# Decoder with routed experts on one core: work among the first tiles and in the final normalisations spread over other engines

### What does this kernel compute?

```python
logits = jnp.einsum('bsd,ed->bse', tgt, Wr) + br
top_v, top_i = jax.lax.top_k(logits, 2)
top_w = jax.nn.softmax(top_v, axis=-1)
router_w = jnp.sum(one_hot(top_i, 8) * top_w[..., None], axis=-2)
h = jax.nn.relu(jnp.einsum('bsd,efd->bsef', tgt, W1) + b1)
o = jnp.einsum('bsef,edf->bsed', h, W2) + b2
tgt2 = jnp.einsum('bsed,bse->bsd', o, router_w)
y = _layer_norm(tgt + tgt2, gamma, beta)      # the expert layer's own norm
x = _layernorm(x + y, axis=-1)                # the decoder's last norm, x = tgt
```

### What does the change do?

- Steps. `POOL_SPLITS` goes from 4 to 5: POOL makes expert 4's low halves, after its last scatter into `slots`, and ACT scales expert 4's raw weights first. ACT's `split_high(1, 4)` goes behind `attended_inv_std(7)`. DVE's six remaining splits (experts 5 to 7) start at n = 3 instead of n = 4. `expert_of_tile` moves from n = 2 to n = 1, `tile_map` from n = 3 to n = 2. Tiles 5 to 7 are copied by ACT, not DVE (`XT` = 5). The three `plus_beta` among the tiles come before the first tile.
- GpSimd's order: the third pause goes, and `low_rows(6)` is made ahead of `scatter(5, 1)` instead of behind it.
- After the steps. x2 is added quarter by quarter inside `returns`, and the first two `returns` come ahead of PE's waits for pair 7 and for beta. For the first two quarters ACT normalises the sum (scale and bias, out of PSUM into SBUF), with a bias that DVE makes (`first_bias`), and POOL multiplies by gamma. The order of DVE's, ACT's and SP's work changes with it.
- One semaphore is used twice instead of two once (`s_pat`).

```diff
@@ -63,7 +63,9 @@
 XB = 3
 RAW = 5
 HEAD = 4
-POOL_SPLITS = 4
+POOL_SPLITS = 5
+XT = 5
+ACT_NORMED = 2
...
-            for n, w in enumerate((slice(XP, PAIRS), slice(0, 2), slice(2, 4), slice(4, 6), slice(6, XP))):
-                if 1 <= n < 4:
-                    sp_.wait_ge(f_out, n)
-                else:
-                    sp_.wait_ge(f_outv, 2 if n else 1)
+            for w, done, count in ((slice(0, 2), f_out, 1), (slice(2, 4), f_out, 2), (slice(XP, PAIRS), f_outv, 1),
+                                   (slice(6, XP), f_outv, 2), (slice(4, 6), f_out, 3)):
+                sp_.wait_ge(done, count)
                 sp_.dma_start(out[:, w, :], x1[:, w, :]).then_inc(s_store, 16)
...
                 if t >= 2:
-                    pe.wait_ge(t_xv, min(t - 1, E))
-                if t - 2 >= E:
+                    pe.wait_ge(t_xv, min(t - 1, XT))
+                if t - 2 >= XT:
...
 
             def returns(q):
                 w = slice(2 * q, min(2 * q + 2, XP))
+                added(SUM_AT[q], x2[:, w, :], start=True)
                 pe.wait_ge(g_ld[q], 16)
                 added(SUM_AT[q], got[:, w, 0, :])
                 added(SUM_AT[q], got[:, w, 1, :], stop=True).then_inc(f_y, 1)
@@ -837,21 +840,19 @@
                 pe.wait_ge(f_scaled, q + 1)
                 added(NORM_AT[q], acc[:, w, :], stop=True).then_inc(f_sum, 1)
 
+            returns(0)
+            returns(1)
             pe.wait_ge(t_hl, len(SEQUENCE))
-            pe.wait_ge(t_acc, E)
             pe.wait_ge(m_x2b, PAIRS)
-            for q in range(4):
-                added(SUM_AT[q], x2[:, 2 * q:min(2 * q + 2, XP), :], start=True)
-            returns(0)
             with_beta(0)
-            returns(1)
-            with_beta(1)
             returns(2)
             with_x2(0)
+            pe.wait_ge(t_acc, E)
+            with_beta(1)
+            returns(3)
+            with_x2(1)
             with_beta(2)
-            returns(3)
             with_beta(3)
-            with_x2(1)
             with_x2(2)
             with_x2(3)
 
@@ -1121,7 +1122,6 @@
             turned_copy(PAIRS - 1)
             route_weights(2)
             high_rows(PAIRS - 3)
-            split_high(1, RAW - 1)
             turned_sum(PAIRS - 2)
             route_weights(3)
             attended_inv_std(PAIRS - 2)
             route_weights(4)
             attended_inv_std(PAIRS - 1)
+            split_high(1, RAW - 1)
             act.wait_ge(a_x2t, PAIRS)
             nc.scalar.copy(x7[:, 0, :], bank[:, TURN_BANK, 384:384 + PT]).then_inc(t_x7h, 1)
...
-                if HEAD <= n + 2 < HEAD + TILES and SEQUENCE[n + 2][1] >= E:
+                if HEAD <= n + 2 < HEAD + TILES and SEQUENCE[n + 2][1] >= XT:
                     turned_tile(SEQUENCE[n + 2][1])
...
+            def first_norm(q):
+                act.wait_ge(f_bias, q + 1)
+                for j in (2 * q, 2 * q + 1):
+                    ins = nc.scalar.activation(acc[:, j, :], bank[0:PT, SUM_AT[q], (j % 2) * D:(j % 2 + 1) * D],
+                                               ACT.Identity, bias=nmr1[:, j:j + 1], scale=rstd[:, j:j + 1])
+                ins.then_inc(f_norm1, 1)
+
             def final_norm(q):
-                act.wait_ge(f_bias, q + 1)
...
             final_inv_std(0, False)
+            final_inv_std(1, False)
+            first_norm(0)
+            final_inv_std(2, False)
             final_inv_std(0, True)
-            final_inv_std(1, False)
-            final_inv_std(2, False)
+            first_norm(1)
+            final_inv_std(3, False)
             final_inv_std(1, True)
-            final_inv_std(3, False)
             final_norm(0)
+            final_inv_std(2, True)
             final_inv_std(4, False)
-            final_inv_std(2, True)
             final_norm(1)
             final_inv_std(3, True)
             final_inv_std(4, True)
             final_norm(2)
...
             for n in range(len(SEQUENCE)):
-                if HEAD - 2 <= n < HEAD + E - 2:
+                if HEAD - 2 <= n < HEAD + XT - 2:
                     turned_tile(n + 2 - HEAD)
                 if n + 1 < len(SEQUENCE):
                     hidden_low(n + 1)
                 if SEQUENCE[n][0] == "pair":
                     pair_out(n)
                 if n == 1:
-                    scanned = count_extras()
+                    summed_tiles = expert_of_tile(count_extras())
                 if n == 2:
-                    summed_tiles = expert_of_tile(scanned)
-                if n == 3:
                     tile_map(summed_tiles)
-                if 2 <= n < 4:
-                    split_low(n - 2, RAW - 1)
-                if 4 <= n < 10:
-                    split_low(n % 2, RAW + (n - 4) // 2)
+                if 3 <= n < 9:
+                    split_low((n - 3) % 2, RAW + (n - 3) // 2)
                 if 5 <= n < 5 + EXTRA:
                     expert_of_extra(n - 5)
...
-            def last_pair():
+            def last_centred():
 
                 j = XP
                 dve.wait_ge(t_acc, E)
-                dve.wait_ge(m_x2b, PAIRS)
                 moments(0, lambda j: acc[:, j, :], f_var)
                 dve.wait_ge(f_var, 1)
-                a = own.mark(V.scalar_tensor_tensor(acc[:, j, :], acc[:, j, :], mv[:, j, 0:1], par("gamma", PT),
-                                                    ALU.subtract, ALU.mult))
-                own.need(a)
+                return own.mark(V.scalar_tensor_tensor(acc[:, j, :], acc[:, j, :], mv[:, j, 0:1], par("gamma", PT),
+                                                       ALU.subtract, ALU.mult))
+
+            def last_summed(centred_):
+
+                j = XP
                 dve.wait_ge(f_rstd, 1)
-                a = own.mark(V.scalar_tensor_tensor(acc[:, j, :], acc[:, j, :], rstd[:, j:j + 1], x2b[:, j, :],
-                                                    ALU.mult, ALU.add))
-                own.need(a)
-                moments(0, lambda j: acc[:, j, :], f_var2)
+                dve.wait_ge(m_x2b, PAIRS)
+                own.need(centred_)
+                return own.mark(V.scalar_tensor_tensor(acc[:, j, :], acc[:, j, :], rstd[:, j:j + 1], x2b[:, j, :],
+                                                       ALU.mult, ALU.add))
 
             def returned(q):
 
                 dve.wait_ge(f_y, q + 1)
                 moments(q + 1, returned_at, f_var)
+
+            def centred(q):
+
                 dve.wait_ge(f_var, q + 2)
                 for j in range(2 * q, min(2 * q + 2, XP)):
                     ins = V.scalar_tensor_tensor(acc[:, j, :], returned_at(j), mv[:, j, 0:1], par("gamma", PT),
                                                  ALU.subtract, ALU.mult)
                 ins.then_inc(f_cent, 1)
 
+            def first_bias(q):
+
+                w = slice(2 * q, 2 * q + 2)
+                dve.wait_ge(f_rstd, q + 2)
+                V.scalar_tensor_tensor(nmr1[:, w], mv[:, w, 0], -1.0, rstd[:, w], ALU.mult, ALU.mult).then_inc(f_bias, 1)
+
             def summed(q):
                 dve.wait_ge(f_sum, q + 1)
                 moments(q + 1, normed_at, f_var2)
-            last_pair()
+            centred_last = last_centred()
             returned(0)
-            vector_final(0)
+            summed_last = last_summed(centred_last)
+            first_bias(0)
             returned(1)
+            own.need(summed_last)
+            moments(0, lambda j: acc[:, j, :], f_var2)
+            first_bias(1)
+            returned(2)
+            centred(2)
             summed(0)
-            returned(2)
             final_bias(0)
             summed(1)
             returned(3)
+            centred(3)
+            summed(2)
             final_bias(1)
-            summed(2)
+            vector_final(0)
             summed(3)
             final_bias(2)
             vector_final(4)
...
             scatter(5, 0)
-            pause(2)
+            low_rows(6)
             scatter(5, 1)
-            low_rows(6)
             second_weights(4)
             scatter(6, 0)
             scatter(6, 1)
+            split_low(0, 4)
+            split_low(1, 4)
+            for i in range(PAIRS - 3, PAIRS):
+                plus_beta(i)
...
                                      ).then_inc(t_sc[t % OB], 16)
-                if 2 <= t < 5:
-                    plus_beta(PAIRS - 5 + t)
 
             def scaled(q):
                 w = slice(2 * q, min(2 * q + 2, XP))
-                pool.wait_ge(f_cent, q + 1)
-                pool.wait_ge(f_rstd, q + 2)
-                G.tensor_tensor(acc[:, w, :], acc[:, w, :], rstd[:, w].unsqueeze(2)
-                                .broadcast_to([PT, w.stop - w.start, D]), ALU.mult).then_inc(f_scaled, 1)
+                if q < ACT_NORMED:
+                    pool.wait_ge(f_norm1, q + 1)
+                    by = par("gamma", PT).unsqueeze(1).broadcast_to([PT, w.stop - w.start, D])
+                else:
+                    pool.wait_ge(f_cent, q - ACT_NORMED + 1)
```

(29 more changed lines are left out.)

### What does the profiler show before the change?

How to read it: one execution, slowest core, us unless ns; L and a number is a source line. 1 busy time by engine, 2 the same in 40 slices (tenths; PEclk the granted TensorE clock), 3 DMA queues, 4 the chain that set the end, 5 groups by cost and what they waited for, 6 DMA issues and landing times.

```text
span 192.8 us, 4890 instructions
## 1 busy us (share of the span) xinstructions
PE 175.0 (91%) x1767; PEld 127.2 (66%) x1767; DVE 148.7 (77%) x383; ACT 117.2 (61%) x257; POOL 64.4 (33%) x83
## 2 busy tenths in 40 slices
PE   7999999978899899999999999797897999998950
PEld 6655454563453395674855797596897999998730
DVE  2669999989989988765767777567987889746782
ACT  2189979922646536687687874354564777642364
POOL 5000000000023400049588687630167555550130
PEclk9999999999999999999999999999999999999995
DMA  5999999994799439999767910114033201004102
GB/s 139 335 237 306 241 315 236 390 405 162 192 341 372 123 94 330 300 260 341 196 223 240 338 46 24 36 29 100 16 87 87 73 28 29 27 0 137 47 24 60
DMA packets 13355, 33.58 MB, mean 174 GB/s; under 512 B 2151, under 2 KB 5547, under 8 KB 13331
## 3 DMA queue, kind: packets, MB, share of 16 engines
q1 hardware_dynamic: 12212, 31.65, 54.6%
q0 software_dynamic: 1120, 1.62, 2.9%
HBM read 27.87 MB, written 5.80 MB: 175 GB/s over the span
## 4 chain that ended last, share of the span: by engine, by line
PE 68%; DVE 15%; issue 5%; ACT 4%; POOL 3%; DMA 2%; POOLq 0%; DVEq 0%; ACTq 0%
PE bank L496 9%; PE bank L801 8%; PE bank L551 8%; PE bank L784 7%; PE bank L576 7%; PE bank L506 5%; PE bank L563 4%; PE bank L515 3%; PE bank L824 3%; PE bank L484 3%; PE bank L782 3%; DVE ph L1549 3%; POOL slots L1861 2%; DVE home L1309 2%; DVE neg_max L1440 1%
## 5 line engine op out<-in xcount | busy, mean ns | idle before, releaser
L1948 POOL DMA_INDIRECT ret<-ctx_slot,ctxT_slot x21 | 20.2, 962 | 23.5 <-ACT ctx_slot L1155 13.5
L1142 ACT ACTIVATE ctx_slot<-bank 128x448 f16<-128x448 f32 x29 | 15.7, 543 | 17.0 <-PE bank L784 17.0
L1681 DVE SCALAR_TENSOR_TENSOR ctx_slot<-bank,ctx_slot 128x448 f16<-128x448 f32 x29 | 18.0, 622 | 9.2 <-ACT ctx_slot L1142 8.6
L551 PE MATMUL bank<-ctxT_slot,w_conv 97*64 97x500 f32 x96 | 21.8, 590 | 0.1
L1865 POOL TENSOR_TENSOR home<-home 128x896 f32<-128x896 f32 x1 | 2.1, 2081 | 53.4 <-ACT home L924 53.4
L496 PE MATMUL bank<-xpad,w_conv 128*128 128x448 f32 x48 | 18.2, 537 | 0.0
L1440 DVE TENSOR_REDUCE neg_max<-bank 120x1 f32<-120x1500 f32 x8 | 13.7, 1716 | 3.8 <-PE bank L551 3.8
L1309 DVE TENSOR_TENSOR_SCAN home<-reset,home 128x896 f32<-128x896 f32 x8 | 15.8, 2008 | 0.0
L1861 POOL DMA_INDIRECT slots<-mix,slot_i x14 | 13.4, 958 | 6.0 <-issue 3.8
L782 PE MATMUL bank<-half_sb,b_hl 128*128 128x112 f16 x64 | 12.8, 213 | 2.8 <-DVE home L1697 2.5
L576 PE MATMUL bank<-ctx_slot,ph 125*64 125x96 f32 x336 | 15.4, 248 | 0.0
(11 more groups left out here) (227 smaller groups left out, 433.2 us busy)
## 6 DMA issues: line engine op xcount, KB each, us to landing
ctx_slot<-ctx SPq DMA_DIRECT2D x16, 576.0 KB, 6.0
ctxT_slot<-ctx_T SPq DMA_DIRECT2D x16, 562.5 KB, 8.3
w_raw<-w SPq DMA_DIRECT2D x16, 256.0 KB, 7.0
slots<-w_raw SPq DMA_DIRECT2D x4, 796.2 KB, 24.9
ctxT_slot<-slots SPq DMA_DIRECT2D x21, 56.9 KB, 1.8
convw_sb<-conv_w SPq DMA_DIRECT2D x3, 256.0 KB, 5.6
ctxT_slot<-ret SPq DMA_DIRECT2D x3, 224.0 KB, 3.3
small_sb<-small SPq DMA_DIRECT2D x1, 522.5 KB, 8.2
```

The costliest lines, as they stand in the source:

```text
L551: mm = pe.matmul(bank[j * GAP:j * GAP + rows, n, 0:SN], qk_all[:, at:at + rows], ctxT_slot[:, s, j, n * SN:(n + 1) * SN], start=True, stop ...
L1681: V.scalar_tensor_tensor(hl[:, n % 3, :, 0:cols], bank[:, n % 3, 0:FC * TS].rearrange("p (f t) -> p f t", f=FC) [:, :, 0:cols], 0.0, hh[:, ...
L1948: G.indirect_dma_start(ret[:], bass.IndirectOffsetOnAxis(ap=xs_u[:, t, D + 1:D + 2], axis=0), out_st[:, t % OB, :], None, bounds_check=2 * ...
```

### How fast was the old version?

| what | value |
|---|---|
| median of three runs | 195.3 us (194.76 to 197.42) |
| the profiled execution | 194.64 us |
| its span in the trace | 192.8 us |
| PE, share of the span busy | 91% |
| DVE | 77% |
| ACT | 61% |
| POOL | 33% |

### Faster or slower?

Change in run time: -1.1%.

The changed kernel takes 192.57 us (median of four runs, 192.37 to 193.84) against 195.03 us for the kernel before in the same comparison: a ratio of 0.989, 95% interval 0.986 to 0.993. A second comparison beside the experiments gave 0.988 (0.983 to 0.994). So it is faster by 1.1%, clear of noise but within the 2% border.

The account below looks back on a forecast made before the run. PE bounds the steps, then DVE's queue and hops between four engines; scatters 0.3, steps 2.8 and end 1.3 sum to 4.4 us, taking the profiled execution from 194.64 to 190.2, median 190.9, range 189.2 to 193.4.

Parts of the forecast that it names:

- The three stops: PE's stops behind DVE's queue between tiles 0 and 8: all go, 2.97 us, of which 2.8 us was counted.
- POOL's moved splits are hidden: Before the first tile: POOL's splits and beta additions, 4.1 us at most from 127.1 to 131.2, cost nothing.
- rival A: Before the first tile: POOL's splits hold DVE up, PE's first tile some 2 us late, 192.9 us; chance 6%.
- The page: At 127 to 130 us: by the skill's shared-port rule POOL's moved splits would not meet DVE; sum unchanged.
- The close fit: First tiles: expert search and tile 0's copy end at 132.31, PE wants it at 132.38; 0.15 us of stops kept.
- The scatters: POOL's way to its last scatter, without the third pause: first tile arrives 0.3 us earlier, bounds nothing and 0.36.
- ACT's scalings: Two scalings of 0.61 us on ACT, in the attention stage and before 124.69: they fit gaps and cost nothing.
- After the steps: From the last expert matmul to the span's end: 14.4 us instead of 15.7, a gain of 1.3 us.
- the store order: At the end: the small store goes ahead, so the last is issued right behind ACT's end; 0.3 us.
- rival E: After the steps: TensorE's clock falls, PE's work there takes 5.7 us more, 196.6 us; chance 4%.

Follow-up runs that it names:

- wait_route: The changed kernel with POOL's two moved splits and three additions of beta waiting until DVE has pair 7's weights: 0.9861, 191.77 us.
- beta_late: The changed kernel with only the three additions of beta moved back among tiles 2 to 4: 191.44 us, one run.
- writes: The changed kernel with six POOL memsets where the splits ran, the splits behind them and pair 7's weights, beta additions among the tiles: 192.32 us, one run.
- before_beta: The kernel before with only the three additions of beta moved right behind POOL's last scatter: 197.63 us, one run.
- best: `wait_route` with the additions of beta among the tiles, and `low_rows(6)` and the third pause in their old places: 0.9825, 191.55 us.

### Why was the prediction right in sign and too large?

- **The three stops.** Right: 2.97 us were lost there before, 2.87 of them are gone, and 0.10 is left from tile 0 to tile 8.
- **POOL's moved splits are hidden.** This is the step that failed. I costed POOL's 4 us of work at nothing because POOL was idle and its results were due late, and I weighed rival A by DVE's instructions that read PSUM. I did not list every DVE instruction in 127 to 131 us. The comparison of `choose` is among them, with two inputs in SBUF. It cost DVE 2.4 us, and PE 1.84 us of wait in step 0, in place of its 1.04 us wait for the DMA: tile 0's turn came 5.61 us behind the last scatter's start instead of 4.54, and its copy another 0.76 us late. Rival A, with 192.9 us, was what happened, near the size I gave it (by one long wait, not by two of a split each); I had given it 6%. `wait_route`, `beta_late` and `writes` show the cause.
- **The page.** I said that by the Trainium skill's rule (SBUF — State Buffer, "Who interferes with whom") the moved splits would not meet DVE. The rule was right and my use of it wrong, because my reading of the rows was: not all of DVE's instructions there have an input from PSUM, and the comparison (127.62 before) has none. The rule names just this pair, a VectorE operation with two SBUF inputs against a GpSimd operation that reads SBUF, and `writes` agrees that POOL's writing alone does not hold it (0.17 us).
- **The close fit.** The copy of tile 0 behind the expert search: I kept 0.15 us and it cost 0.76, as the search's four instructions began 2.4 us late (133.49 instead of 131.13, 0.36 of it from the first stage). With the comparison free, in `wait_route`, PE still stops 0.74 us there, but of the copy's 0.90 us 0.79 come from the search running beside POOL. So the fit itself was nearly right; that the search would meet POOL was missed too.
- **The scatters.** 0.3 us predicted, 0.1 measured, for the same reason as with the splits: a comparison of DVE waited for `low_rows(6)`.
- **ACT's scalings.** As predicted: the first cost nothing against the shift that was there already (110.85 is 0.36 behind 110.49). The second and its split ran from 123.94 to 125.22, and ACT's copy of x2 began at 125.18, 0.04 us behind PE's transpose, as it had before.
- **After the steps.** 1.3 us predicted, 1.2 measured, with ACT's last activation 11.97 us behind the last expert matmul where my sum had 12.20. But its terms were wrong in kind: I gave 0.3 us to the store order, which is worth nothing, and PE's order alone brings 1.0 us; moving the normalisation to other engines brings 0.2 to 0.3 at most. The total is right in part by luck.
- **The clock** stayed as it was after the steps, against rival E. Busy time of the stretch in the kernel after, with the columns of the earlier trace rows; the clock is 0.86, 0.83 before:

```profile
176.30:190.80 14.50, 8.18 (x40) 6.01 (x39) 9.19 (x45) 8.13 (x30) 2.25 (x4) 0.86 0.19 60
```

Of 4.4 us, 2.4 are missing against the executions' own times: 1.8 in the steps, 0.2 in the scatters, 0.36 us from the first stage, which is no part of the change, and 0.1 at the end.

### What carries over to other kernels?

Before work is given to an idle GpSimd, list every VectorE instruction that would run beside it, the small ones first, and see which take all their inputs from SBUF; a comparison of 16 columns can wait for microseconds of GpSimd's work, and what counts is who is queued behind it. A semaphore wait can hold the moved work back until such an instruction is over, but look at what the work then meets: in `wait_route` it was the expert search, at 0.79 us. And where several edits are made at one end, measure them one by one: here the simple reordering of PE carried nearly all of it.

### What did the runs show of the hardware that I had not expected?

- GpSimd's instructions that follow each other without a gap shut a two-input VectorE comparison out for the rest of the first split, the whole second and two additions, 2.55 us in one piece. It got in only at the end of the second of three additions (0.81 and 0.82 us behind the start of the first), or at the end of GpSimd's work (129.23 against 129.18).
- VectorE instructions with a single tensor from SBUF were held too. `counts`, of 8 elements, took 0.42 us in `wait_route` (130.89) and 1.01 us in `writes` (131.60) instead of 0.15 and 0.16, and ended each time with GpSimd's second split. In `wait_route` the next steps of the search got in one by one between the additions, unlike the comparison. The low half of hidden rows that began at 130.09 there, inside the splits, with one input from PSUM, kept its 0.62 us.
- The way from the last scatter's start to the first tile's turn on PE, where PE waited for that DMA, took 4.27 us in `before_beta`, 4.43 in `wait_route`, 4.54 before and 5.35 in `best`, with the same DMAs. This spread of 1.1 us is as large as most of the effects above.
